# DLRM tower: another order of TensorE's work in the units, and of the last two units' chunks

### What is the reference?

```python
e = jnp.stack([tbl_t[ids[:, t]] for t in range(16)], axis=1)      # 2048 x 16 x 16
A = jnp.repeat(x0, 16, axis=1)                                    # x0: 2048 x 39 x 16
Bm = jnp.repeat(e, 39, axis=2).reshape(b, 16 * 39, 16)
z = jnp.einsum('bnh,bnd,nk,khd,kd->bkh', A, Bm, alpha, w, hv[..., 0]).reshape(b, 256)
h = jnp.concatenate([z, dense_ctx], axis=1)                       # 2048 x 272
h = jnp.maximum(h @ W_top1 + b_top1, 0.0)                         # 512 wide
h = jnp.maximum(h @ W_top2 + b_top2, 0.0)                         # 256 wide
y = h @ W_top3                                                    # 2048 x 1
```

### What was edited?

The tables of the last two units are gathered in two groups instead of three. Their chunks are taken in the order 0, 2, 1. In every unit `dense_layer` stands ahead of the last contraction and the third layer of the unit before behind it (in the last two units as the diff shows). Unit 1's transposes and its first two spreads stand inside unit 0's contractions. In the last unit, all layers of unit 10 and `dense_layer` stand ahead of the transposes of the second window.

```diff
-LAST_GATHERS = [[2, 3, 6, 13], [7, 8, 10, 11, 12], [14]]
+LAST_GATHERS = [[2, 3, 6, 13, 14], [7, 8, 10, 11, 12]]
+def chunks_of(u):
+    return (0, 2, 1) if u in BY_CHUNK else (0, 1, 2)
...
-            for g in range(4):
+            for g in KEPT_FIRST + (0, 3):
                 keep(1, g)
...
             for g in range(4):
                 keep(2, g)
+            empty("eT", 1)
...
-            def unit(u):
-                first_layer(0, u - 1)
-                transpose_e(u)
-                first_layer(1, u - 1)
-                spread_e(u, 0)
-                spread_e(u, 1)
-                second_layer(u - 1)
-                spread_e(u, 2)
-                contract(0, u)
-                third_layer(u - 1)
-                for k in range(1, NPIECE):
-                    contract(k, u)
-                dense_layer(u)
             contract(0, 0)
             spread_e(0, 1)
             spread_e(0, 2)
-            for k in range(1, NPIECE):
-                contract(k, 0)
+            transpose_e(1)
+            contract(1, 0)
+            spread_e(1, 0)
+            contract(2, 0)
+            spread_e(1, 1)
+            contract(3, 0)
             dense_layer(0)
+            contract(4, 0)
+
+            def unit(u):
+                first_layer(0, u - 1)
+                if u > 1:
+                    transpose_e(u)
+                first_layer(1, u - 1)
+                if u > 1:
+                    spread_e(u, 0)
+                    spread_e(u, 1)
+                second_layer(u - 1)
+                spread_e(u, 2)
+                for k in range(4):
+                    contract(k, u)
+                dense_layer(u)
+                contract(4, u)
+                third_layer(u - 1)
+
             for u in range(1, BY_CHUNK[0]):
                 unit(u)
-            for u in BY_CHUNK:
-                transpose_chunk(0, u)
-                first_layer(0, u - 1)
-                spread_e(u, 0)
-                first_layer(1, u - 1)
-                transpose_chunk(1, u)
-                contract(0, u)
-                spread_e(u, 1)
-                transpose_chunk(2, u)
-                contract(1, u)
-                spread_e(u, 2)
-                second_layer(u - 1)
-                contract(2, u)
-                contract(3, u)
-                third_layer(u - 1)
-                contract(4, u)
-                dense_layer(u)
+            u = LAST - 1
+            transpose_window(0, u)
+            first_layer(0, u - 1)
+            spread_e(u, 0)
+            first_layer(1, u - 1)
+            spread_e(u, 2)
+            contract(0, u)
+            transpose_window(1, u)
+            contract(1, u)
+            spread_e(u, 1)
+            second_layer(u - 1)
+            contract(4, u)
+            contract(2, u)
+            third_layer(u - 1)
+            contract(3, u)
+            dense_layer(u)
+
+            u = LAST
+            transpose_window(0, u)
+            first_layer(0, u - 1)
+            spread_e(u, 0)
+            first_layer(1, u - 1)
+            spread_e(u, 2)
+            contract(0, u)
+            second_layer(u - 1)
+            contract(1, u)
+            third_layer(u - 1)
+            contract(4, u)
+            dense_layer(u)
+            transpose_window(1, u)
+            spread_e(u, 1)
+            contract(2, u)
+            contract(3, u)
             first_layer(0, LAST)
```

More of the change, by code:

```diff
@@ L107, with pieces_of, products_to @@
 BY_CHUNK = (LAST - 1, LAST)
-LAST_GATHERS = [[2, 3, 6, 13], [7, 8, 10, 11, 12], [14]]
-LAST_ROWS = [4 * D, E_ROWS[1], E_ROWS[0]]
+LAST_GATHERS = [[2, 3, 6, 13, 14], [7, 8, 10, 11, 12]]
 assert sorted(t for tables in LAST_GATHERS for t in tables) == sorted(GATHERED)
-assert set(E_WINDOWS[0][:4]) == set(LAST_GATHERS[0]) and all(c > 0 for c in meets([10, 11, 12, 7, 8])) and meets([14]) == [2]
+assert set(E_WINDOWS[0]) == set(LAST_GATHERS[0]) and E_WINDOW_OF == [0, 1, 0]
+def chunks_of(u):
+    return (0, 2, 1) if u in BY_CHUNK else (0, 1, 2)
+def pieces_of(u):
+    return [2 * c + l for c in chunks_of(u) for l in range(2 if c < 2 else 1)]
+def products_to(u, c):
+    return max(n + 1 for n, k in enumerate(pieces_of(u)) if k // 2 == c)
 def uses_of(u):
@@ L120, in uses_of @@
         return [("b0", u - 1), ("b1", u - 1), ("y", u - 1)]
-    layers = [("b", u - 1), ("y", u - 1)] if u > 0 else []
-    e = [("e0", u), ("e1", u), ("e2", u)] if u in BY_CHUNK else [("eT", u)]
-    return e + layers + [("a0", u), ("a1", u)]
+    if u == LAST:
+        return [("e0", u), ("b", u - 1), ("y", u - 1), ("a0", u), ("a1", u), ("e1", u)]
+    if u in BY_CHUNK:
+        return [("e0", u), ("e1", u), ("b", u - 1), ("y", u - 1), ("a0", u), ("a1", u)]
+    if u == 0:
+        return [("eT", 0), ("eT", 1), ("a0", 0), ("a1", 0)]
+    return ([("eT", u)] if u > 1 else []) + [("b", u - 1), ("a0", u), ("a1", u), ("y", u - 1)]
 USES = [use for u in range(LAST + 2) for use in uses_of(u)]
+BANK_OF = {use: n % NSC for n, use in enumerate(USES)}
+BANK_OF[("b0", LAST)], BANK_OF[("b1", LAST)] = BANK_OF[("y", LAST - 1)], BANK_OF[("e1", LAST)]
+BANK_OF[("y", LAST)] = BANK_OF[("a0", LAST)]
 def emptied_in(u):
@@ L133, in emptied_in @@
     a0, a1, b, y = [(name, u - 1) for name in ("a0", "a1", "b", "y")]
[L134 to L137, removed]
+    before = [("y", u - 2)] if 2 <= u <= BY_CHUNK[0] else []
+    if u == LAST:
+        return [("e0", u), a0, a1, b, y, ("e1", u)]
+    if u in BY_CHUNK:
+        return before + [("e0", u), a0, a1, ("e1", u), b, y]
+    if u < LAST:
+        return before + [a0] + ([("eT", u)] if u > 1 else []) + [a1, b]
     return [a0, a1, ("b0", u - 1), ("b1", u - 1), y]
@@ L176, in interaction_tower @@
         e_nat = sb("e_nat", [P, STEPS * SUB, NG])
-        e_t = sb("e_t", [P, 3, W])
+        e_t = sb("e_t", [P, 2, W])
         x_nat = [sb(f"x_nat{u}", [P, SUB, FPAD * H]) for u in range(2)]
@@ L216, in interaction_tower @@
         LOOKUP_BANK = [bank[0:4], bank[0:4], [sc[1], e_rep[1], e_rep[2], sc[2]]]
+        KEPT_FIRST = (1, 2)
         AL_BANK = bank[4:7]
@@ L229, in interaction_tower @@
         gathered = [sem(f"gathered{u}") for u in range(BY_CHUNK[0])]
-        gathered_chunk = {u: [sem(f"gathered{u}_{c}") for c in range(3)] for u in BY_CHUNK}
+        gathered_chunk = {u: [sem(f"gathered{u}_{c}") for c in range(2)] for u in BY_CHUNK}
         dense_in = sem("dense_in")
@@ L247, in scratch @@
         def scratch(name, s):
-            n = USES.index((name, s))
-            return n % NSC, n // NSC
+            k = BANK_OF[name, s]
+            return k, sum(BANK_OF[use] == k for use in USES[:USES.index((name, s))])
         idx_dram = nc.dram_tensor("idx16", [NDENSE, B], F16, kind="Internal").ap()
@@ L412, in empty @@
                 elif name[0] == "e":
-                    c = int(name[1])
-                    nc.scalar.activation(e_t[0:LAST_ROWS[c], c, 0:P], src[0:LAST_ROWS[c], 0:P], ACT.Copy).then_inc(free, 1)
+                    w = int(name[1])
+                    nc.scalar.activation(e_t[0:E_ROWS[w], w, 0:P], src[0:E_ROWS[w], 0:P], ACT.Copy).then_inc(free, 1)
                 elif name[0] == "a":
@@ L501, in _ @@
             for u, (s, at, wd) in enumerate(UNITS):
-                for c in range(3):
+                for at_c, c in enumerate(chunks_of(u)):
                     dve.wait_ge(x_in[c][s % 2], 16 * (s // 2 + 1))
-                    dve.wait_ge(e_full, 3 * u + c + 1)
+                    dve.wait_ge(e_full, 3 * u + at_c + 1)
                     x = xp[c][s % 2][:].rearrange("p (h n) -> p h n", n=W)[:, :, at:at + wd]
                     for l in range(2 if c < 2 else 1):
-                        n = NPIECE * u + 2 * c + l
+                        n = NPIECE * u + pieces_of(u).index(2 * c + l)
                         if n >= NPR:
                             dve.wait_ge(contracted, n - NPR + 1)
-                        parts = 2 if (u, c) == (LAST, 2) else 1
+                        parts = 2 if n == NPIECE * LAST + NPIECE - 1 else 1
                         rows = HALF_H // parts
@@ L537, in lookup @@
                 pe.wait_ge(oh_ready[n % NOH], n // NOH + 1)
-                if pair > 0 and c == 0:
+                if 0 < pair < NPAIR - 1 and c == 0:
                     pe.wait_ge(oh_kept, 4 * pair)
@@ L544, in lookup @@
                 parts = small_parts[0:VP, NA + CHUNK0[t] + c].rearrange("p a d -> p (a d)")
-                for g in range(4):
+                for g in (0, 3, 1, 2):
+                    if pair == NPAIR - 1 and c == 0 and g in KEPT_FIRST:
+                        pe.wait_ge(oh_kept, 4 * (pair - 1) + KEPT_FIRST.index(g) + 1)
                     ins = nc.tensor.matmul(LOOKUP_BANK[pair][g][64 * side:64 * side + 64, :], parts,
@@ L571, in transpose_e @@
                 pe.wait_ge(gathered[u], 16 * len(GATHERED) * (wd // P))
+                if u == 1:
+                    pe.wait_ge(oh_kept, 4 * (NPAIR - 1) + 1)
                 dst, full = fill("eT", u)
@@ L577, in transpose_e, with transpose_window @@
```

(25 more changed lines are left out.)

### What did one profiled run look like?

How to read it: one execution, slowest core, us unless ns; L and a number is a source line. 1 busy time by engine, 2 the same in 40 slices (tenths; PEclk the granted TensorE clock), 3 DMA queues, 4 the chain that set the end, 5 groups by cost and what they waited for, 6 DMA issues and landing times. The chain is left out here.

```text
span 221.5 us, 4930 instructions
## 1 busy us (share of the span) xinstructions
PE 190.8 (86%) x2082; PEld 142.4 (64%) x2082; DVE 145.5 (66%) x158; ACT 54.4 (25%) x154; POOL 154.5 (70%) x164
## 2 busy tenths in 40 slices
PE   0087989959849997999799799999999989999996
PEld 0043558845415873785487387988787969679784
DVE  3499999969995099279539909391918373654640
ACT  3200180241301310312142031413131322232324
POOL 4777777777777777777777777777777777777100
PEclk9999999999995999999999999999999999999999
DMA  6759999999896999899699888999815940000000
GB/s 163 196 189 359 378 270 278 277 187 368 270 223 125 251 359 269 177 295 333 137 206 405 179 132 350 199 214 346 178 19 173 325 92 10 10 7 9 3 3 0
DMA packets 36477, 44.12 MB, mean 199 GB/s; under 512 B 26684, under 2 KB 30024, under 8 KB 33224
## 3 DMA queue, kind: packets, MB, share of 16 engines
q1 hardware_dynamic: 30800, 41.36, 64.3%
q0 software_dynamic: 5120, 1.32, 5.9%
q10 hardware_dynamic: 536, 1.13, 1.6%
HBM read 38.52 MB, written 5.28 MB: 198 GB/s over the span
## 5 line engine op out<-in xcount | busy, mean ns | idle before, releaser
L337 POOL DMA_INDIRECT e_nat<-in_tbl_dram,ids x160 | 154.3, 964 | 51.1 <-issue 48.5
L516 DVE TENSOR_TENSOR prod<-x_odd,bank 128x1024 f32<-128x1024 f32 (+2 forms) x31 | 45.4, 1526 | 32.7 <-issue 28.3
L516 DVE TENSOR_TENSOR prod<-x_even,bank 128x1024 f32<-128x1024 f32 (+1 forms) x30 | 45.3, 1572 | 25.4 <-issue 25.0
L624 PE MATMUL bank<-prod,c_all 128*32 128x128 f32 (+1 forms) x960 | 48.3, 317 | 11.8 <-DVE prod L516 11.1
L546 PE MATMUL bank<-late,small_parts 125*64 125x512 bf16 x216 | 34.8, 393 | 16.2 <-DVE late L492 13.4
L624 PEld LDWEIGHTS bank<-prod,c_all 128*32 128x32 f32 x960 | 26.8, 109 | 27.6 <-DVE prod L516 17.5
L492 DVE TENSOR_SCALAR late<-x_odd,const 125x2048 bf16<-125x2048 f16 x54 | 36.4, 744 | 3.5 <-PE bank L546 2.0
L546 PEld LDWEIGHTS bank<-late,small_parts 125*64 125x64 bf16 x216 | 19.0, 112 | 27.7 <-issue 16.6
L653 PE MATMUL bank<-z,late 128*128 128x128 f32 (+1 forms) x192 | 34.4, 324 | 0.0
L653 PEld LDWEIGHTS bank<-z,late 128*128 128x128 f32 x192 | 28.0, 197 | 4.0 <-ACT z L402 1.2
L670 PE MATMUL bank<-h,late 128*128 128x128 f32 (+1 forms) x192 | 30.6, 312 | 0.0
(11 more groups left out here) (40 smaller groups left out, 104.5 us busy)
## 6 DMA issues: line engine op xcount, KB each, us to landing
x_even<-x_by_f SPq DMA_DIRECT2D x12, 1024.0 KB, 10.8
x_odd<-x_by_f SPq DMA_DIRECT2D x12, 1024.0 KB, 7.6
x_by_f<-x_t SPq DMA_DIRECT2D x32, 160.0 KB
x_nat<-in_r_x_dram SPq DMA_DIRECT2D x8, 624.0 KB, 5.7
e_nat<-in_tbl_dram,ids POOLq DMA_INDIRECT x160, 2.4
x_odd<-idx SPq DMA_DIRECT2D x4, 512.0 KB, 7.1
prod<-in_sel_a_dram SPq DMA_DIRECT2D x1, 1280.0 KB, 11.3
x_odd<-idx ACTq DMA_DIRECT2D x2, 512.0 KB, 4.5
```

Of the source, the lines that this page charges most:

```text
L337: nc.gpsimd.indirect_dma_start(e_nat[:, g, n * D:(n + 1) * D], None, T[f"tbl_{t}"], bass.IndirectOffsetOnAxis(ap=ids[:, g, t:t + 1], axis= ...
L516: nc.vector.tensor_tensor(into[:, h:h + rows], x[:, h:h + rows], e, ALU.mult).then_inc(prod_ready, 1)
L624: ins = nc.tensor.matmul(zp[32 * q:32 * q + 32, half * W:half * W + wd], c_all[:, k, pair, :], piece[n % NPR][:, pair * wd:(pair + 1) * wd ...
```

### What were the times without the change?

| | |
|---|---|
| median of three runs | 224.73 us |
| the profiled execution's own time | 223.32 us |
| its span, mean granted clock | 221.5 us, 0.985 |
| PE busy | 190.8 us (86%) |
| DVE busy | 145.5 us (66%) |
| POOL busy | 154.5 us (70%), in steps of 1.25 us per gather |
| ACT busy | 54.4 us (25%) |
| start of the z copies of units 1, 2, 3, 4 | 89.31, 108.07, 126.83, 140.48 us |
| start of the z copies of units 9, 10, 11 | 192.64, 203.56, 214.38 us |
| one product piece of a narrow unit on DVE | about 1.15 us (5 in 5.75 us) |
| one contraction of a narrow unit on PE | 0.65 us, two in a row 1.08 us |
| spread of a chunk in a narrow unit | 0.5 us (chunk 2) to 1.1 us (chunk 0) |

### What happened to the run time?

The kernel now needs 1.4% more time.

| | before | after |
|---|---|---|
| median | 224.64 us (22 runs) | 227.06 us (22 runs, 225.24 to 231.04) |
| ratio after to before, 95% interval | | 1.0142 (1.0115 to 1.0170) |
| the profiled execution's own time | 223.32 us | 227.1 us |
| its span, mean granted clock | 221.5 us, 0.985 | 225.1 us, 0.962 |
| z copy of unit 1 starts | 89.31 us | 89.34 us |

The kernel became 1.4% slower. "z copy" is the copy of a unit's contracted values by ScalarE, the last step before its layers. Up to unit 10 the profiled execution was 1.92 us ahead of the one before. The last unit took 2.70 us more from z copy to z copy (13.52 against 10.82), and what follows the last z copy took 2.8 us more: -1.92 + 2.70 + 2.82 = 3.6 us of span.

What follows compares the result with a forecast made beforehand. The prediction took gathers to hold unit 9, leaving 1.6 us of the front's gain, and a serial last unit to cost 3.2 us: -1.6 + 3.2 = +1.6 us, so 226.3 us, range 223.8 to 227.8.

Steps and rivals of the forecast that it cites:

- The last unit comes 3.2 us later, as everything in it is in series: In unit 11, serial steps after the first layer take 10.0 us, ending the last contraction at 217.3 instead of about 214.1.
- the sum's last-unit term: The +3.2 us for unit 11, counted to the end of its last contraction, 217.3 against about 214.1 us before.
- The gathers hold unit 9, so 1.6 us are gained in the units before: Unit 9's last gather lands at 182.3, so its transposes come 1.6 us earlier than 183.84; the rest becomes waiting for gathers.
- forecast for the dense columns: Dense columns moved into the wait before the last contraction bring 0.2 us per wide unit, about nothing per narrow one.
- Unit 10, forecast as even: In the last-unit part of the forecast, unit 10 comes out even, neither gaining nor losing time.
- z of unit 1 comes some 6 us early: At the front, unit 1 transposed and spread inside unit 0 lets products start at about 69.3 instead of 77.0 us.
- The sum: Whole kernel: -1.6 us before the last unit plus 3.2 us in it gives +1.6 us, so 226.3 us.
- the stated range: Whole kernel's time: 223.8 to 227.8 us around the predicted 226.3 us.

### Why was the prediction right in direction and too small?

The main cause of the measured outcome is the last unit's order. Putting all of unit 10's layers and the dense columns ahead of the last transposes makes the last unit a chain of steps in series, and it leaves TensorE idle just before the last layers, so these run at the lower clock. With that order alone put back the kernel took 222.60 us where the changed one took 227.06 (1.7% less by the ratios to the kernel before); from unit 10's z copy (ScalarE's copy of the unit's contracted values) to the end it then takes 17.9 us, as before the change, and 23.5 us with the change.

- **"The last unit comes 3.2 us later, as everything in it is in series": right.** From the end of the first layer's second half to the end of the last contraction the forecast was 10.0 us; it took 10.2, against 6.8 before. The part ahead of that became 0.5 us shorter, so from unit 10's z copy to unit 11's it took 13.52 us instead of 10.82, 2.7 us more. With the waits filled by matmuls of no use it is 2.9 us more to the end.
- **The step that failed is the sum's last-unit term: it ended at the last contraction and took the layers behind it at their old length.** TensorE had 2.17 us of work in the 4 us before 214 us, with waits of 0.46 and 1.37 us; then the granted clock fell to 0.50, which is 1.2 GHz. The first and second layer of the last unit took 3.78 and 3.21 us instead of 2.05 and 2.02, and the stretch behind the last z copy 9.9 us instead of 7.1: 2.8 us that weren't in the sum. Three more profiles with this last unit, of kernels changed elsewhere, put the loss at 1.5 to 2.3 us, as the second layer was slow in part or not at all (2.04 to 2.62 us). That the idle time before them is the cause was shown by filling it: with short matmuls in those waits and nothing else changed, the same layers took 2.05 and 2.02 us. The Trainium skill, "TensorE: Matmul & The Clock Gate", section "What's actually happening", says that the clock gate has only two levels and that activity lifts the lower one; the trace agrees, with 1.00 and 0.50 granted.
- **"The gathers hold unit 9, so 1.6 us are gained in the units before": the size came out near, 1.9 us by unit 10 (203.56 to 201.64), in part by luck.** In the profiled execution the front brought no lead for the gathers to take back. The lead grew elsewhere: 0.2 us in each of units 2 and 3, as forecast for the dense columns, 0.7 us in unit 4, and it stood at 1.2 us at unit 9 (192.64 to 191.47). Unit 10, forecast as even, took 10.17 us instead of 10.92, which made it 1.9. Unit 9's last gather was issued at 180.47 us and let the transposes go at 182.74, 2.3 us later, but they had waited for only 0.25 us. That gathers do cap an early front is shown by the other kernels, and where they had a lead, unit 3 took it and not unit 9. Of eight kernels with unit 1's z copy anywhere from 83.1 to 89.3 us, six had unit 9's at 191.0 to 193.2 us, and two, which waited for gathers at unit 8, at 195.0 and 197.2. The two with the earliest unit 1 (83.05 and 84.65 us) waited 4.4 and 4.2 us for the gathers of unit 3, which landed 4.7 and 4.9 us after their issue, and ran at the lower clock behind that. With half of the gathers of units 2 to 9 left out no wait for them was left behind unit 1, and the kernel was faster than the changed one, by 1.6% in the medians and 3.4% in its two shortest runs.
- **"z of unit 1 comes some 6 us early": wrong in the profiled execution.** It came at 89.34 us, against 89.31. Unit 1's transposes now stand ahead of unit 0's second contraction, and TensorE waited 3.92 us there for gathers that I had not looked up, then ran at the lower clock to about 71 us. Looking up their issue, 55.62 us, would not have been enough: at the median landing of 2.3 us they would have been in time, but they took 6.7 us, with the DMA engines at a share of 0.95 and more. A part of the 6 us was also never the order's: the old order in unit 0 ran without a dip of the clock in one execution and had that z at 84.65 us. The nearest pair without a dip there, the new order at 83.05 us (with the last unit's order put back) and the old order at 84.65, puts the worth of the early transposes at 1.6 us; it is one execution of each. The miss did not show in the sum, which counted only 1.6 us of that gain.
- **The sum.** Forecast -1.6 + 3.2 = +1.6 us. Measured in the trace -1.9 + 2.7 + 2.8 = +3.6 us, and 1.4% of the time over all runs where 0.7% was forecast. The missing term is the clock's 2.8 us. The measured 227.06 us lies inside the stated range, but the range named no cause of that size.

What stays open: matmuls in the waits gave the last layers their clock back in the trace, but that kernel's ratio to the kernel before was 1.0109 (1.0054 to 1.0164) against the changed kernel's 1.0142 (1.0115 to 1.0170), so a gain in the time itself is not shown. In its profile a late gather at unit 8 cost more than the fillers saved. Why some executions land that gather late and others don't was not tried.

### What carries over to other kernels?

When a reorder puts waits just ahead of a run of matmuls, cost those matmuls at the lower clock too: here waits of 0.46 and 1.37 us were in the sum as time, and what they did to the layers behind them, 1.5 to 2.8 us, was not. Before crediting an early gain to the end, find the engine that runs at its own pace beside the chain (here the gathers, one per 1.25 us) and look at the slack at every point where the two meet, not at one of them: here unit 3 took back what unit 9 was expected to. Work hoisted ahead in an in-order queue brings its own input wait with it: check when that input lands, with the loads that run beside it, not only whether the slot ahead is idle.

### What did the runs show of the hardware that was not expected?

- A gather lands 2.3 us after its issue in the median of the changed kernel. Gathers issued while the DMA engines were busy let TensorE go much later: 6.7 us at unit 1 of the changed kernel, 4.7 and 4.9 us at unit 3 of two others, and some 7.8 us at unit 8 of a fourth, issued during an x load with the DMA engines at a share of 0.99 (375 GB/s). The load is not the whole cause: at unit 8 of the changed kernel, with a share of 0.99 (367 GB/s), it was at most 4.3 us. The Trainium skill, "DMA: Bandwidth & Descriptors", section "SWDGE vs HWDGE vs iDMA", says that each DMA engine goes round its internal queues in turn; that fits a gather sharing the engines with a load, but no run here separates it from a slower memory.
- The clock's dips do not stand in the same place in every execution, nor in every kernel with the same front: with unit 0's code as changed, the profile of the changed kernel has one at 62 to 73 us and that of the kernel with the last order put back has none there, but one behind the 4.4 us wait at 110 us. At the front the first had waited 3.92 us for gathers and the second 1.76.
- One float32 matmul of the program is two matmul instructions on TensorE: matmuls of no use put into a wait, 12 in one kernel and 6 in another, show as 24 and 12 in the rows, in 2.90 and 1.55 us.
